# Macaron block on 8 cores: second layer of expert 0 issued one pair earlier in the first mixture, and the gate weights, their transpose and their copy one pair earlier in the second

## What was changed

In the first mixture, `second(0)` is issued at pair 1 ahead of `first(4)`, the first half of expert 2's first layer. In the second mixture the gate weights are made on VectorE after pair 2's split and no longer after pair 3's, turned on TensorE at pair 3 and no longer 4, and copied after pair 4's split and no longer 5's.

```diff
+AHEAD = (0,)
...
                 for j in range(PAIRS):
+                    if j // 2 in AHEAD and j % 2:
+                        second(j // 2)
                     if j + LOOKAHEAD < PAIRS:
                         first(j + LOOKAHEAD)
...
-                    if j % 2:
+                    if j // 2 not in AHEAD and j % 2:
                         second(j // 2)
...
-WT_AT = [5, 4]
+WT_AT = [5, 3]
 BIAS_BEHIND, BIAS_MM_AT = 3, 9
-WEIGHTS_AT, ROWS_AT, BIAS_AT = 3, 5, 8
+WEIGHTS_AT, ROWS_AT, BIAS_AT = 2, 4, 8
```

## The program it belongs to

```python
def _L0_ffn_ref(x, Wr1, br1, Wr2, br2, Ws1, bs1, Ws2, bs2, We1, be1, We2, be2):
    logits = relu(xf @ Wr1 + br1) @ Wr2 + br2
    gates = softmax(logits, axis=-1)
    tg, ti = top_k(gates, 2)
    tg = softmax(tg / 2, axis=-1)
    out = silu(xf @ Ws1 + bs1) @ Ws2 + bs2
    for e in range(8):
        h = silu(xf @ We1[e] + be1[e]) @ We2[e] + be2[e]
        w = sum(tg * (ti == e), axis=-1)
        out = out + w[:, None] * h
...
x = x + 0.5 * _L0_ffn_ref(_layernorm(x), ...)     # first mixture
x = x + _L0_attn_ref(_layernorm(x), ...)          # state space
x = x + 0.5 * _L0_ffn_ref(_layernorm(x), ...)     # second mixture, same weights
x = x + 0.5 * _L1_ffn_ref(_layernorm(x), ...)     # channel mixing
x = x + _L1_attn_ref(_layernorm(x), ...)          # splats
x = x + 0.5 * _L1_ffn_ref(_layernorm(x), ...)     # channel mixing
```

## The kernel as it stood

| | |
|---|---|
| time, median of 3 | 103.92 us |
| profiled execution: time; span of its slowest core | 104.69 us; 102.9 us |
| spans of the cores | 101.4 to 102.9 us |
| granted clock of the cores | 0.996 to 1.000 |
| TensorE matmul, busy | 94.0 us (91%) |
| VectorE, busy | 74.9 us (73%) |
| ScalarE, busy | 65.8 us (64%) |
| one 128x256 matmul of a split product, in the chain | 0.12 us |
| first mixture's pairs; second mixture's pairs | 7.8 to 40.0 us; 54.9 to 82.9 us |

### Profiler output for the unedited kernel

The page is one execution under the profiler, slowest core; times in us unless marked ns, Lnnn a source line. Parts: engine busy times, 40 slices in busy tenths (PEclk is TensorE's granted clock), DMA queues, the critical chain, the costliest instruction groups (busy, mean ns, idle before and its releaser), DMA issues.

```text
span 102.9 us, 1988 instructions; the slowest of 8 cores (101.4 to 102.9 us)
## 1 busy us (share of the span) xinstructions
PE 94.0 (91%) x700; PEld 87.5 (85%) x700; DVE 74.9 (73%) x267; ACT 65.8 (64%) x143; POOL 7.4 (7%) x19
## 2 busy tenths in 40 slices
PE   5999699999999999899999999999999879988680
PEld 5997499999999998889987999999998877856470
DVE  5545698749596699637875879976799987883871
ACT  4156837546835782857728698877777538967660
POOL 1000000027000000019600000000000000000000
PEclk9999999999999999999999999999999999999998
DMA  2999999991000000000000000035000000000001
GB/s 62 146 287 288 317 318 339 312 322 57 0 6 3 0 0 0 0 0 6 0 0 0 0 0 3 3 139 189 36 0 0 6 0 0 0 0 0 0 3 51
DMA packets 2473, 7.45 MB, mean 72 GB/s; under 512 B 280, under 2 KB 800, under 8 KB 2336
## 3 DMA queue, kind: packets, MB, share of 16 engines
q1 hardware_dynamic: 2464, 7.33, 23.4%
HBM read 7.19 MB, written 0.14 MB: 71 GB/s over the span
## 4 chain that ended last, share of the span: by engine, by line
PE 68%; DVE 13%; DMA 7%; issue 5%; ACT 4%; DVEq 0%
PE y L1025 16%; DMA w_bc<-w_rows 6%; PE z L960 6%; PE z L961 5%; PE z L962 5%; PE y L947 5%; PE y L952 4%; PE z L968 4%; DVE xh L533 2%; PE y L1117 2%; DVE acc L738 2%; PE z L1052 1%; PE z L1185 1%; DMA w_rows<-wT 1%; PE SA L983 1%
## 5 line engine op out<-in xcount | busy, mean ns | idle before, releaser
L393 ACT ACTIVATE hidden<-z,early_params 128x256 f32<-128x256 f32 x72 | 30.0, 470 | 15.3 <-PE z L962 14.2
L960 PE MATMUL z<-xT_hi,w_hi 128*128 128x256 f32 x64 | 19.3, 301 | 0.9 <-ACT hidden L393 0.9
L961 PE MATMUL z<-xT_lo,w_hi 128*128 128x256 f32 x64 | 18.0, 281 | 0.0
L962 PE MATMUL z<-xT_hi,w_lo 128*128 128x256 f32 x64 | 17.9, 280 | 0.0
L1025 PE MATMUL y<-w_raw,hidden 128*128 128x128 f32 x144 | 17.5, 276 | 0.0
L1025 PEld LDWEIGHTS y<-w_raw,hidden 128*128 128x128 f32 x144 | 16.7, 192 | 0.1
L960 PEld LDWEIGHTS z<-xT_hi,w_hi 128*128 128x128 f32 x64 | 12.1, 189 | 1.5 <-ACT hidden L393 1.3
L961 PEld LDWEIGHTS z<-xT_lo,w_hi 128*128 128x128 f32 x64 | 12.1, 189 | 0.1
L962 PEld LDWEIGHTS z<-xT_hi,w_lo 128*128 128x128 f32 x64 | 12.0, 188 | 0.0
L716 DVE TENSOR_TENSOR h_lo<-hidden,h_hi 128x512 fp32r<-128x512 f32 x14 | 9.6, 690 | 1.4 <-ACT h_hi L421 1.2
L655 DVE SCALAR_TENSOR_TENSOR x_res<-y,half_gates,x_res 128x128 f32<-128x128 f32 x18 | 5.5, 345 | 4.4 <-PE y L1025 4.4
(11 more groups left out here) (239 smaller groups left out, 188.9 us busy)
## 6 DMA issues: line engine op xcount, KB each, us to landing
w_raw<-w SPq DMA_DIRECT2D x8, 512.0 KB, 10.6
side_params<-side SPq DMA_DIRECT2D x1, 1221.0 KB, 16.1
w_raw<-w SPq DMA_DIRECT2D x2, 256.0 KB, 4.9
w_bc<-w_rows SPq DMA_DIRECT2D x1, 512.0 KB, 5.9
w_bc<-w_rows SPq DMA_DIRECT2D x1, 384.0 KB, 6.5
early_params<-early SPq DMA_DIRECT2D x1, 171.0 KB, 3.1
x_res<-x SPq DMA_DIRECT2D x1, 128.0 KB, 2.1
out<-x_res SPq DMA_DIRECT2D x2, 64.0 KB, 1.7
```

What stands on the lines that cost most here:

```text
L393: last = act.activation(h_of(q, i + n2), z[j % Z_BANKS][:, n2 * TOK:(n2 + 1) * TOK], ACT.Silu, bias=bias1(q, i + n2))
L960: pe.matmul(dst, hi, m_hi, start=start, stop=False)
L961: pe.matmul(dst, hi, m_lo, start=False, stop=False)
L962: return pe.matmul(dst, lo, m_hi, start=False, stop=stop)
```

## A guess before measuring

The prediction took TensorE to set the pace in both mixtures, standing still only where something reaches it late. From 103.92 us it took 0.8 for the first mixture and 0.5 for the second: 102.6 us, range 102.2 to 103.2.

## Timing with the edit

Run time went down by 0.9%.

| | before | after |
|---|---|---|
| time, median of 5 runs | 103.92 us (103.79 to 104.11) | 103.02 us (102.79 to 103.23) |
| ratio of the two, 95% interval | | 0.991 (0.988 to 0.994) |
| profiled execution: time | 104.69 us | 103.06 us |
| its spans by core | 101.4 to 102.9 us | 100.8 to 101.3 us |

The kernel became 0.9 us faster. In several of the experiments the granted clock fell on part of the cores, in kernels with and without the change; there, beside the times, the mean span of the cores whose clock stayed at 0.994 or more is compared ("undisturbed cores").

What follows compares the result with a forecast made beforehand.

Steps and rivals of the forecast that it cites:

- The profile names ScalarE: First mixture, TensorE idle 11.81 to 12.70 us: expert 2's first layer waits for VectorE's weight split, ended 12.56, not ScalarE's silu.
- The gap closes and 0.8 us come off: First mixture: expert 0's second layer (1.78 us) fills the 0.9 us gap before expert 2; expert 3's tie costs about 0.1.
- The strongest objection: First mixture: later tanh delays VectorE's splits of experts 4 to 7, costing TensorE 1.6 us, time 104.2; slower given 0.04.
- An earlier w_bc: Second mixture: w_bc lands 1.4 us earlier; VectorE's 1.52 us stand nearly vanishes, with TensorE's wait for pair 15's split: 0.5 us.
- The sum: Whole kernel: 103.92 us less 0.8 (first mixture) and 0.5 (second mixture) gives 102.6 us; the serial tail passes this on.
- The other cores hardly touch the result: Other cores, up to 1.5 us shorter, probably wait less and gain less, which hardly touches the slowest core.

## Review

### Why the prediction was right in direction and too high in size

**The main cause** of the 0.9 us is in the first mixture. Before, TensorE stood idle for 0.55 to 1.66 us on each of the eight cores of the profiled execution, from the end of the plain products until expert 2's weights had been loaded and split; below this is called the stand. Now expert 0's second layer, which was ready, runs in that time. Between the profiled executions of before and after, the average core became 0.84 us faster up to the second mixture and 0.20 us in it. Two other kernels show that it is this wait and not the order as such. With expert 2's load cut into halves, so that the split could begin earlier, and everything else as before, the kernel took 103.37 us where the one before took 104.61 on the same chip, and the changed kernel 103.29. With the order changed and the second mixture as before, it took 105.25 us against 105.81 on a chip where most cores ran at a clock of 0.97 to 0.985. There the spans of the cores that kept the full clock became 0.74 us shorter on average by the order alone (101.05 us, of only 6 cores, against 101.79), and on a third chip 0.44 us (101.22 against 101.66).

**Step by step:**

- *The profile names ScalarE as what TensorE waited for, but it is the split of expert 2's weights.* Right. On seven of the eight cores the profile itself names the split (w_lo) at this place; only core 1, whose row was read, named the silu.
- *The gap closes and 0.8 us come off.* About right for the profiled execution, 0.84 us on the average core and 1.14 us on core 1; less elsewhere, 0.74 and 0.44 us on the average core at full clock of two other chips, and 0.6 us in the time of the first of these. Expert 3's product still waits 0.2 to 0.33 us on three cores, 0.15 us behind the end of its split, which follows expert 2's.
- *The strongest objection: a later tanh holds up VectorE's splits, and TensorE waits 0.4 us for each of four experts.* This did not come. VectorE waits up to 1.1 us for the tanh, but behind expert 3's product the timelines of all eight cores show no wait of TensorE in the first mixture. It was close: expert 4's split ends 0.15 us before its product starts, so there is no slack left.
- *An earlier w_bc (the gate weights, loaded for all partitions) takes another 0.5 us off.* The mechanism is as said: VectorE's wait of 1.52 us and TensorE's of 0.38 on core 1 have gone, worth 0.67 us there, and making, turning and copying the gate weights one pair earlier, with the first mixture as before, took about 0.5 us off on each of two chips (ratios of 0.995). But this price is paid only by a core on which the first weighting starts over about 7.16 us behind the copy of the gates; from there it is one to one. In the profiled execution of before that held for four cores, with 0.66, 0.44, 0.35 and 0.12 us, and not at all for the other four, 0.2 on average; the kernel with only the gate weights earlier gained 0.2 and 0.3 us on the average core at full clock.
- *The sum, 103.92 - 0.8 - 0.5.* This is the step that failed: 1.3 us were to come off, and 0.9 did. The 0.5 us for w_bc is the term that was sized too high beside the other one: with the stand filled or shortened, the earlier w_bc added 0.1 us in one comparison of times and 0.28 us on the average core in another, both given below. Both terms were also read from an execution of 104.69 us and taken off a median of 103.92. In that execution the slowest cores had a late w_bc besides the stand: its longest span fell from 102.9 to 101.3 us, 1.6 in all, while the median fell by 0.9. A price that one execution in its tail shows in full can't be taken from the median in full.
- *The other cores hardly touch the result.* Wrong as a picture: with the waits gone all eight cores lie between 100.8 and 101.3 us, and the slowest can be any of them. Before, it was core 1, with 0.90 us of stand and 0.66 us for w_bc, and not core 5 with the longest stand, 1.66 us: that core paid nothing for w_bc, had begun its plain products 0.6 us earlier (8.23 against 8.84 us), and its span was 102.1 us against 102.9.

**Still open** is how the 0.9 us of the median divide. For the average core at full clock the parts seem to add up: on one chip the changed order alone took off 0.44 us and both parts 0.72 (100.94 us against 101.66). For the time, which goes by the slowest core, they do not: with the load of expert 2 in halves and the gates as late as before the kernel took 103.37 us, with both parts 103.29 on the same chip, and the 0.1 us between them is less than the intervals can show; the two parts alone gave 0.6 and 0.5 us on another chip, where the clock fell in both. Open too is why the halved load gained so much: it left up to 0.60 us of the stand, and expert 2's first layer began only 0.5 us earlier on average (11.84 against 12.35 us) than in the kernel with the old order and early gates, profiled on that chip. The kernel before was not profiled there.

### What to carry to other kernels

A wait for a load differs from core to core and from run to run, and a kernel on all cores is timed by the core that ends last, which need not be the one with the longest single wait. Where work that is ready can stand in front of it, its length stops counting, and a smaller first transfer shortens it. For a wait that is paid only past some slack, find the slack first, by comparing cores that waited with cores that did not, and take the profiled execution's own time, not the median, as the one its waits belong to. A row that names a releaser on one core is worth a look at the same row on the others.

### What the runs showed of the hardware

The load of w_bc, 512 KB written out of 4 KB in DRAM, varies much with the same code: in the kernel with the order alone changed, the weighting began between 6.23 us (no wait for it) and 8.08 us behind the copy on the eight cores of one execution. It costs nothing until the slack is used, as above.

The granted clock fell to a level of its own in some runs. On one chip, cores 2 and 3 of the changed kernel, beside cores 0 and 1 of the same die at full clock; the windows view of core 2, us, busy time of each engine, clock, share and rate of DMA:

```profile
12.00:16.00 4.00, 3.93 (x34) 3.75 (x33) 3.32 (x18) 2.35 (x8) 0.00 (x0) 0.98 1.00 315
16.00:20.00 4.00, 4.00 (x32) 3.94 (x32) 3.31 (x8) 2.32 (x7) 0.00 (x0) 0.81 0.97 326
20.00:40.00 20.00, 20.00 (x149) 19.71 (x149) 12.93 (x27) 10.54 (x25) 2.56 (x7) 0.81 0.16 57
```

The clock falls from 1.00 of the upper level, 2.4 GHz, to 0.81 of it, neither of the two usual levels, after TensorE has been busy almost without a pause (7.93 of the 8 us from 8 to 16), and stays there to the end of the span, which becomes 110.6 us instead of 101. The Trainium skill, "TensorE: Matmul & The Clock Gate", section "Seeing it yourself", describes a peak-current limiter that "takes the whole die to K/N = 13/16", that is 0.8125. The traces agree with its level; they differ in that two cores of a die fell and the other two did not. In a core that fell for part of the time only (core 1, with only the order of the first mixture changed) the clock was 0.81 from 20 to 32 us and back at 1.00 by 36, with TensorE busy throughout.

Whether the change brings this about is open: on one chip 15 of 16 executions without the stand had it and none of 11 with it, on another none of 8 without the stand (filled or shortened) and 3 of 23 with it, and on a third most cores had it briefly in all kernels. On that third chip too it came more often without the stand: of cores 0 to 3, 88 of 180 kept the full clock with the stand, and 6 of 88 with the order changed or the load in halves. So the times of these two kernels there are held up by the clock, and their gain of about 0.6 us is rather too small than too large. On the first of these chips the two medians stood 9 us apart, so a gain of 0.9 us says little about a chip where the clock falls.
